# A graph network of 14 aggregation stages: gathered rows split into three bfloat16 parts, three products with a bfloat16 one-hot for each chunk; weighted stages gather 16 tiles and not 18

**Profile.** One profiled execution on the slowest core, in us unless ns is written; L12 is line 12 of the kernel. 1 busy time (PEld: TensorE's weight loads), 2 busy tenths in 40 slices (PEclk: granted clock), 3 DMA queues, 4 the chain that ended last, 5 costly groups with the idle time before them and its releaser, 6 DMA issues.

```text
span 6724.7 us, 71467 instructions
## 1 busy us (share of the span) xinstructions
PE 5667.6 (84%) x25953; PEld 3279.3 (49%) x26124; DVE 2164.9 (32%) x7414; ACT 316.6 (5%) x856; POOL 4810.2 (72%) x4960
## 2 busy tenths in 40 slices
PE   0013260989999999899999999999999999999998
PEld 0011130645655555555555555555555555555555
DVE  8983510223333222222222233222223332222244
ACT  0000000000000000000000000000000000000000
POOL 4787777777767777777577676776767767677676
PEclk9856685999999999999999999999999999999999
DMA  9776140656687767688888888888888888888887
GB/s 368 283 305 216 41 143 7 207 174 199 211 270 218 215 203 220 183 316 288 286 295 284 300 294 289 284 284 297 293 291 292 293 291 288 285 293 291 311 290 238
DMA packets 607097, 1703.88 MB, mean 253 GB/s; under 512 B 133754, under 2 KB 352307, under 8 KB 505208
## 3 DMA queue, kind: packets, MB, share of 16 engines
q1 hardware_dynamic: 341738, 1338.11, 56.9%
q0 software_dynamic: 157616, 240.14, 11.6%
q10 hardware_dynamic: 107388, 120.98, 5.2%
HBM read 1476.66 MB, written 223.40 MB: 253 GB/s over the span
## 4 chain that ended last, share of the span: by engine, by line
PE 64%; POOL 20%; issue 7%; DMA 6%; DVE 3%; POOLq 0%; SPq 0%; ACT 0%; ACTq 0%; DVEq 0%
PE pwide L1121 35%; PE pwide L1117 16%; POOL counts L641 11%; PE pstep L1151 9%; POOL ring_f L685 6%; DMA ring_f<-table,f_src 5%; POOL weights L641 3%; PE pwide L1209 1%; DVE room L1311 1%; DVE lane_val L1316 1%; DVE room L1317 1%; PE pwide L1208 0%; PE pwide L1167 0%; PE pwide L1171 0%; PE pwide L1204 0%
## 5 line engine op out<-in xcount | busy, mean ns | idle before, releaser
L685 POOL DMA_INDIRECT ring_f<-table,f_src x3492 | 3316.8, 950 | 1355.1 <-issue 916.1
L1121 PE MATMUL pwide<-room,acc 128*128 128x512 f32 (+1 forms) x3920 | 1757.5, 588 | 20.7 <-DMA room<-weights 20.7
L1121 PE MATMUL pwide<-room,hcur 128*128 128x512 f32 (+1 forms) x3136 | 1403.1, 587 | 0.0
L1151 PEld LDWEIGHTS pstep<-hot,ring_f 128*128 128x128 f32 x7272 | 997.8, 192 | 680.7 <-issue 541.5
L1692 DVE TENSOR_SCALAR hot<-iota,f_win,f_wgt 128x64 f32<-128x64 f32 x2916 | 734.2, 333 | 1587.2 <-PE pstep L1151 1564.0
L1151 PE MATMUL pstep<-hot,ring_f 128*128 128x64 f32 x7272 | 970.6, 267 | 264.8 <-DMA ring_f<-in_x,f_src 177.5
L641 POOL DMA_INDIRECT counts<-lane_val,lane_idx x725 | 807.2, 1113 | 323.9 <-issue 247.0
L1121 PEld LDWEIGHTS pwide<-room,acc 128*128 128x128 f32 x3920 | 704.4, 191 | 655.9 <-issue 606.4
L1117 PE MATMUL pwide<-room,hcur 128*128 128x512 bf16 (+2 forms) x2622 | 789.9, 368 | 239.8 <-DMA room<-counts 237.0
L1117 PE MATMUL pwide<-room 128*128 128x512 bf16 (+2 forms) x2652 | 971.2, 367 | 2.8 <-issue 0.2
L1121 PEld LDWEIGHTS pwide<-room,hcur 128*128 128x128 f32 x3136 | 561.7, 191 | 503.6 <-issue 463.7
(11 more groups left out here) (331 smaller groups left out, 2427.7 us busy)
## 6 DMA issues: line engine op xcount, KB each, us to landing
room<-weights SPq DMA_DIRECT2D x693, 1024.0 KB
room<-counts SPq DMA_DIRECT2D x495, 512.0 KB
room<-weights SPq DMA_DIRECT2D x162, 768.0 KB
weights<-zz SPq DMA_DIRECT2D x56, 1792.0 KB
counts<-zz ACTq DMA_DIRECT2D x44, 1568.0 KB, 8.4
ring_f<-table,f_src POOLq DMA_INDIRECT x3492
room<-counts SPq DMA_DIRECT2D x100, 384.0 KB
room<-weights SPq DMA_DIRECT2D x63, 512.0 KB
```

What stands on the lines that cost most here:

```text
L685: pool.indirect_dma_start(out=ring_f[:, slot, :], out_offset=None, in_=rows_from[:, :], in_offset=bass.IndirectOffsetOnAxis(ap=f_src[:, c: ...
L1121: ins = pe.matmul(bank[:, 0:w * P], x_of(a)[:, first + o, :], room[:, n % SLOTS, o * w * P:(o + 1) * w * P], start=begins, stop=ends)
L1151: ins = pe.matmul(bank[:, low:low + WIN], row, one, start=begins, stop=ends and not own, skip_group_check=True)
```

**Old kernel.**

- time, median of 3 runs: 6723.45 us (6717.89 to 6725.76)
- the profiled execution: 6726.56 us, its span 6724.7 us
- TensorE busy (matmul / weight load): 5667.6 us, 84% / 3279.3 us, 49%
- VectorE busy: 2164.9 us, 32%
- ScalarE busy: 316.6 us, 5%
- GpSimd busy: 4810.2 us, 72%
- HBM read / written: 1476.66 MB / 223.40 MB

**Task.**

```python
# x (6250, 128); src, dst: 106250 edges sorted by dst; edge_weight (106250,)
agg(h)[n] = sum of h[src[e]] over the edges e with dst[e] == n
x = layernorm(x + sage(relu(sage(x))))     # stages 0, 1: agg / degree, two 128x128 products each
x = layernorm(x + gcn64(x))                # stage 2: agg of 64 columns
x = layernorm(x + gcn(relu(gcn(x))))       # stages 3, 4
h = x
for l in range(3):                         # stages 5 to 13, the weighted ones
    out, y = h @ W[l, 0], h
    for k in (1, 2, 3):
        y = segment_sum(w[:, None] * y[src], dst)       # w = dinv[src] * edge_weight * dinv[dst]
        out = out + y @ W[l, k]
    h = relu(layernorm(h + out + bias[l]) * gamma[l] + beta[l])
x = layernorm(x + h)
```

**Change tried.** The product of gathered rows and one-hot is made in bfloat16. ScalarE writes the rows (times the weight, in weighted stages, where the one-hot held it before) rounded to bfloat16; VectorE subtracts that from the scaled rows, rounds the rest, subtracts again, and writes the third part; it makes the one-hots of three chunks in one operation. TensorE multiplies each of the three parts with the one-hot. The parts have buffers for four batches of three chunks; the ring of gathered rows shrinks from 36 to 24 slots, and a slot is free when VectorE has made the parts, not when TensorE has multiplied. ScalarE and VectorE walk over the beats, and make the parts of a batch SOON = 3 beats ahead of its product. In the weighted stages 16 tiles are sparse and 33 dense (18 and 31 before); so the scattered list has 567 columns, not 532.

```diff
-HOTS = 27
+RS = 24
+PB = 4
...
-QUOTA = [32, 154, 72, 142, 132]
+QUOTA = [34, 164, 77, 152, 140]
...
-FH = 5
+SOON = 3
...
-LATE = Split([4, 4, 4, 4, 2], [4] * 7 + [3], 9, -2, last=2)
+LATE = Split([4, 4, 4, 4], [4] * 7 + [3, 2], 9, -2, last=2)
...
-LISTS.append(Lanes(300, CHUNKS, LATE.ns * P, N))
+LISTS.append(Lanes(265, CHUNKS, LATE.ns * P, N))
...
-        windows = hot[:, :, :].rearrange("p s (h d) -> p (s h) d", d=WIN)
+        shorts = hot[:, :, :].rearrange("p s d -> p (s d)").bitcast(BF16)
+        windows = shorts[:, 0:PB * HB * WIN].rearrange("p (s d) -> p s d", d=WIN)
+        row_low = shorts[:, PB * HB * WIN:PB * HB * (WIN + P)].rearrange("p (s d) -> p s d", d=P)
+        row_high, row_mid = (ring_f[:, RS + i * PB * HB // 2:RS + (i + 1) * PB * HB // 2, :].rearrange(
+            "p s d -> p (s d)").bitcast(BF16).rearrange("p (s d) -> p s d", d=P) for i in range(2))
...
-                        pair, slot = divmod(c, CHP)
-                        if PAIR0[a] + pair > 0:
-                            freed = (PAIR0[a] + pair - 1) * STP + slot
-                            pool.wait_ge(batch_done, freed // HB + 1)
+                        turn, slot = divmod(PAIR0[a] * CHP + c, RS)
+                        if turn:
+                            pool.wait_ge(row_parts_in, ((turn - 1) * RS + slot) // HB + 1)
...
-                for a in range(STG):
-                    for r in range(SPLITS[a].ng):
-                        post(a, r)
+                for a, p in enumerate(SPLITS):
+                    for b in range(-SOON, p.turns[-1] + 2):
+                        for batch in p.batches_at(b + SOON):
+                            high_rows(a, batch)
+                        if not turns_back(KINDS[a]):
+                            for r in p.groups_at(p.ends, b):
+                                sums_out(a, r)
+                        if turns_back(KINDS[a]):
+                            for r in p.groups_at(p.turns, b):
+                                turned_out(a, r)
+                        for r in p.groups_at(p.turns, b - 1):
+                            if KINDS[a] == 2:
+                                hidden_out(a, r)
+                            moved_out(a, r)
+                        if turns_back(KINDS[a]):
+                            for r in p.groups_at(p.ends_turned, b):
+                                sums_out(a, r)
+
+            def high_rows(a, batch):
+                n = BATCH0[a] + batch
+                (turn, slot), at = divmod(n * HB, RS), n % PB * HB
+                if n >= PB:
+                    act.wait_ge(batch_done, n - PB + 1)
+                for i in range(HB):
+                    act.wait_ge(chunk_in[slot + i], (turn + 1) * 16)
+                    if a >= STAGES:
+                        ins = act.activation(row_high[:, at + i, :], ring_f[:, slot + i, :], ACT.Copy,
+                                             scale=f_wgt[:, batch * HB + i:batch * HB + i + 1])
+                if a < STAGES:
+                    ins = act.activation(row_high[:, at:at + HB, :], ring_f[:, slot:slot + HB, :], ACT.Copy)
+                ins.then_inc(row_high_in, 1)
...
-                    pe.wait_ge(hot_built, BATCH0[a] + batch + 1)
+                    pe.wait_ge(row_parts_in, BATCH0[a] + batch + 1)
...
-                pe.wait_ge(chunk_in[i], (PAIR0[a] + pair + 1) * 16)
-                one, row = windows[:, ((BATCH0[a] + batch) * HB + n) % HOTS, :], ring_f[:, i, :]
-                ins = pe.matmul(bank[:, low:low + WIN], row, one, start=begins, stop=ends and not own, skip_group_check=True)
+                at_ = ((BATCH0[a] + batch) * HB + n) % (PB * HB)
+                for k, rows_ in enumerate((row_high, row_mid, row_low)):
+                    ins = pe.matmul(bank[:, low:low + WIN], rows_[:, at_, :], windows[:, at_, :], start=begins and k == 0,
+                                    stop=ends and not own and k == 2, skip_group_check=True)
...
-                    for batch in range(p.batches):
-                        n = BATCH0[a] + batch
-                        if n >= HOTS // HB:
-                            dve.wait_ge(batch_done, n - HOTS // HB + 1)
-                        for i in range(HB):
-                            ins = one_hot(a, batch * HB + i)
-                        ins.then_inc(hot_built, 1)
-                        due(n)
-                for n in range(BATCH0[STG], BATCH0[STG] + FH + 1):
-                    due(n)
-
-            def due(n):
-                for a, p in enumerate(SPLITS):
-                    for r in range(p.ng):
-                        if BATCH0[a] + p.moved_on(r) == n:
+                    for b in range(-SOON, p.turns[-1] + 2):
+                        for batch in p.batches_at(b + SOON):
+                            row_parts(a, batch)
+                        for r in p.groups_at(p.turns, b - 1):
                             post(a, r)
 
-            def one_hot(a, s):
-                pair, c = divmod(s, CHP)
-                to, at = windows[:, (BATCH0[a] * HB + s) % HOTS, :], f_win[:, pair, c:c + 1]
+            def row_parts(a, batch):
+                n, (pair, c) = BATCH0[a] + batch, divmod(batch * HB, CHP)
+                slot, at = n * HB % RS, n % PB * HB
+                rows_, high = ring_f[:, slot:slot + HB, :], row_high[:, at:at + HB, :]
+                mid, low = row_mid[:, at:at + HB, :], row_low[:, at:at + HB, :]
+                if n >= PB:
+                    dve.wait_ge(batch_done, n - PB + 1)
+                places = f_win[:, pair, c:c + HB].rearrange("p (s a) -> p s a", a=1).broadcast_to([P, HB, WIN])
+                nodes = iota[:, 0:WIN].rearrange("p (a d) -> p a d", a=1).broadcast_to([P, HB, WIN])
+                V.tensor_tensor(windows[:, at:at + HB, :], nodes, places, ALU.is_equal)
+                dve.wait_ge(row_high_in, n + 1)
                 if a < STAGES:
-                    return V.tensor_scalar(to, iota[:, 0:WIN], at, None, ALU.is_equal)
-                return V.tensor_scalar(to, iota[:, 0:WIN], at, f_wgt[:, pair * CHP + c:pair * CHP + c + 1],
-                                       ALU.is_equal, ALU.mult)
+                    ins = V.tensor_tensor(rows_, rows_, high, ALU.subtract)
+                else:
+                    for i in range(HB):
+                        ins = V.scalar_tensor_tensor(rows_[:, i, :], rows_[:, i, :],
+                                                     f_wgt[:, batch * HB + i:batch * HB + i + 1], high[:, i, :],
+                                                     ALU.mult, ALU.subtract)
+                then(ins)
+                then(V.tensor_copy(mid, rows_))
+                V.tensor_tensor(low, rows_, mid, ALU.subtract).then_inc(row_parts_in, 1)
```

More of the change, by code:

```diff
@@ L60 @@
 STG = 14
-FH = 5
-assert STP % HB == 0 and HOTS % HB == 0 and 2 * MIX + 4 == CHP
+SOON = 3
+assert STP % HB == 0 and RS % HB == 0 and 2 * MIX + 4 == CHP
 KINDS = [0, 1, 2, 3, 4] + ["hop1", "hop2", "hop3"] * LAYERS
@@ L87, in __init__ @@
         self.turns.append(max(self.order[-1][0] + 1, self.turns[-1] + last))
+        self.ends = [o[0] for o in self.order]
+        self.ends_turned = [max(e, t + 1) for e, t in zip(self.ends, [-1] + self.turns)]
         self.zeros = 7 * (len(dense) - 1) + -(-TILES // (28 if dense[-1] == 1 else 7))
@@ L99, in batches_by, with batches_at, groups_at @@
         return sum(self.beat_of(i) <= beat for i in range(self.batches))
-    def moved_on(self, r):
-        return min(self.batches_by(self.turns[r] + 1), self.batches) + FH
+    def batches_at(self, beat):
+        return [i for i in range(self.batches) if self.beat_of(i) == beat]
+    def groups_at(self, beats, beat):
+        return [r for r in range(self.ng) if beats[r] == beat]
     def group(self, pair):
@@ L158 @@
 WB = SPAN // HB
-assert SPAN % HB == 0 and HOTS * WIN <= (SPAN - 7) * P and SPAN >= MIX + 3 and SPAN >= BODY
+assert SPAN % HB == 0 and PB * HB * (WIN + P) <= 2 * (SPAN - 7) * P and SPAN >= MIX + 3 and SPAN >= BODY
+assert RS + PB * HB <= CHP
 AHEAD_UNITS = 6
@@ L394, in program @@
             "v_begun off_ready fast_rows p_fast v_x in_h fast_go parts_rdy")
-        chunk_in = [sem(f"chunk_in{c}") for c in range(CHP)]
+        chunk_in = [sem(f"chunk_in{c}") for c in range(RS)]
         unit_in = [sem(f"unit_in{i}") for i in range(SLOTS)]
-        (unit_used, hot_built, batch_done, x_rdy, rows_out, z_done, f_zt_ps, f_zt_done, f_h_ps, f_h_done,
+        (unit_used, row_high_in, row_parts_in, batch_done, x_rdy, rows_out, z_done, f_zt_ps, f_zt_done, f_h_ps, f_h_done,
          lin_done, po_done, f_var, f_sd, xo_rdy, fin_rdy, f_chain, f_kept, f_back, f_out) = names(
-            "unit_used hot_built batch_done x_rdy rows_out z_done f_zt_ps f_zt_done f_h_ps f_h_done "
+            "unit_used row_high_in row_parts_in batch_done x_rdy rows_out z_done f_zt_ps f_zt_done f_h_ps f_h_done "
             "lin_done po_done f_var f_sd xo_rdy fin_rdy f_chain f_kept f_back f_out")
```

(41 more changed lines are left out.)

**Predicted.** TensorE was taken to bound the nine weighted stages. From 6723 us, 144 us were subtracted (16 us a stage) and 12 us added for stalls at borders, with 0 for the first five stages: about 6590 us, range 6490 to 6700.

**After the run.** About level: a run takes 0.26% more time than it did.

The time rose to 6741.59 us (median of 12 runs, 6732.99 to 6763.13) from 6726.2 us (12 runs beside them). The ratio is 1.0026, with a 95% interval of 1.0017 to 1.0034. The forecast was 6590 us, range 6490 to 6700. The profiled execution took 6742.86 us, its span 6740.6 us.

The account below looks back on a forecast made before the run.

Parts of the forecast that it names:

- 12 us in all for the stalls: Added at borders because the split stands between a row's landing and its product, in program order with group work: 12 us.
- 0 for the first five stages: First five stages: TensorE's chunk gain of 72 us mostly not collected, counted as 0.
- The rival that the forecast named: VectorE's 8 us group work outlasts four batch buffers: 2 us for 13 groups, nine stages, 234 us; 6825 us; chance 0.16.
- VectorE's work (221 us of splits a stage beside the old): Weighted stages: VectorE's batches of three take 221 us a stage beside its old work and fit in 410 us.
- the price of 2.3 us a batch: VectorE: about 2.3 us a batch of three, from 0.333 us a one-hot; three scaled subtractions are 1.0 of it.
- TensorE's gain there is not collected: First five stages: 720 chunks at 0.10 us gain TensorE 72 us, mostly not collected.
- The reason given: First five stages: 35 extra scatters at 1.29 us cost nearly full GpSimd (155 operations in 200 us) 45 us.
- TensorE's sum: Each weighted stage: 72 us of chunks removed, 35 us of bfloat16 products and 21 us of dense products added.
- the 72 written: TensorE in a weighted stage: the 324 old chunks removed, at 0.22 us each, put at 72 us.
- the net of 16: TensorE in each weighted stage: net -16 us, all on the path, -144 us in nine.
- That TensorE alone bounds a weighted stage: Nine weighted stages: TensorE bounds, busy 434.5 of 450 us, with GpSimd at 323 and VectorE at 148.

**Why the prediction was wrong.**

- **The main cause of the outcome.** The new products and the new cut into tiles are worth 2.6%, and the making of the parts takes all of it back. With ScalarE and VectorE not touching the gathered rows, and TensorE's products unchanged in number and shape, the kernel took 0.9738 of the time before; with the parts made it takes 1.0026. The difference, 2.9% or about 194 us, is the price of the parts as their making is placed. TensorE sees it as waiting: its products wait 213.5 us for the last operation of a split, where they waited 86.2 us for rows of the table. Leaving out VectorE's part of the making alone gives back 127 us (0.9837); the other 67 us are ScalarE's first part, the landing of rows in both engines' program order, and the slots' release after the split, which were taken away together and not one by one.
- **The term that failed.** The forecast allowed 12 us in all for the stalls of a split that stands in program order with the group work, and counted 0 for the first five stages. The changed kernel ends stage 4 80 us later than before, at 2924 us for 2844, and its last stage takes 465 us, not 435, where about 419 (435 less 16) was forecast: 126 us in two places, of the 152 by which the forecast was short. Some of the 80 us belong to the new cut into tiles, which alone ended stage 4 16 us later, 13 of them in stage 0; the new products alone ended stage 4 59 us later. The rival that the forecast named, group work on VectorE that holds up the splits, was the right mechanism for the last stage, with 234 us put on it and a chance of 0.16. It was put on the nine weighted stages alone, and half of the loss lies before them.
- **Why the split fits and still stalls.** The forecast compared VectorE's work (221 us of splits a stage beside the old) with the stage's length and found room. There is room, and the price of 2.3 us a batch was right (2.34): in the last stage VectorE is busy for 310 of 466 us. But both engines work in program order. In one stretch of that stage a group's two layer norms took VectorE from 6330.8 to 6340.5 us, ScalarE waited inside the same group, no gather was late, the next split came 13.3 us after the last, and TensorE stood 6.42 us. With the parts made one beat earlier, and no work removed, that stage fell from 466 to 437 us.
- **The first five stages.** The forecast took 0 for them. That TensorE's gain there is not collected was right for stages 3 and 4 (750 us for 751). The reason given, GpSimd full with 35 more scatters at 1.29 us, was wrong: with the longer list and the new cut alone, stages 1 to 4 took 428, 303, 372 and 379 us, for 425, 303, 372 and 379 before. The stages that lose are 0, 1 and 2 (19, 19 and 43 us), and they lose nearly as much with the products alone (16, 15 and 44 us). Without VectorE's split stages 1 and 2 get 19 and 20 us back; with ScalarE out of it too, stage 2 gets 8 more. The form of the stall differs from the last stage's: making the parts one beat earlier gave back only 4 us in stages 1 to 4 together. In stage 2 ScalarE stands 144 us in all, up to 15.9 us at a time, for rows that have not landed, with group work behind them in its program; that this is what costs the stage is argued, not shown by a run of its own. Letting GpSimd run further ahead of the products with its gathers (nine units of dense work for six) left stage 2 at 345 us. Of stage 2 15 us are left even with the rows off both engines. There TensorE still waits 21.9 us for one-hots, which VectorE made nine batches ahead before and now makes three beats ahead, between group work; no run gave the one-hots their old lead back, so it is not shown that this is all of it.
- **TensorE's sum was right.** A chunk was put at 0.12 us, from 0.22, and the beat's timeline shows 0.11. (324 chunks at 0.22 are 71 us and not the 72 written; the net of 16 stands.) A weighted stage was forecast 16 us shorter. A layer has three weighted stages, its hops. Second hops went from 422 to 405 us on average, with 16 us less of TensorE in stage 6. First hops gained only 9 to 15 us, and the third hops, which end with a layer norm, 9 and 1 us in the first two layers and -30 in the last.
- **That TensorE alone bounds a weighted stage was half right.** The forecast read GpSimd's 323 busy us of 450 as room. But the kernel before issues 324 gathers on end, 0.95 us of work and 0.30 us of gap each, so the 341 operations of that window fill 426 us. 405 us of gathers plus 22 us at the border are the 427 us of a stage. The run with the new products and 18 tiles shows it: TensorE had 399 us of work in stage 6, and the stage took 437, with no pause between its gathers. That the second hops gained their 17 us is owed to the 16 tiles and their 288 gathers: with the new products and 18 tiles they took 438 us. The two halves of the change belong together: alone they cost 2.7% and 1.1%, together 0.3%.
- **The clock.** The stalls cost twice. In the last stage the granted clock was 0.94 (0.98 before, and 0.98 with the rows taken off both engines), and TensorE needed 405 us for what it did in 387 us in the run with the rows off both. Around the wait of 6.42 us the granted clock was 1.00 in the 13 us up to 6338, 0.50 from 6341 to 6347 us (the lower of TensorE's two levels, 1.2 GHz for 2.4), and 0.99 behind it. The first products after the wait start 0.05 us apart (two from 6344.12 to 6344.22), those before it 0.03 us (two from 6335.47 to 6335.53).

**What to carry to other kernels.**

A faster product that needs its operand prepared puts an engine that works in program order between the DMA and TensorE. Ask not whether the preparation fits into the engine's idle share, but how long the longest uninterrupted piece of other work on that engine is, and whether lead and buffers cover it plus one preparation; here a lead of three beats of 2.9 us did not cover 10 us of group work and 3.6 us of making the next parts. And look at whether gathers run on end before TensorE is called the limit: the stage in which TensorE was busy for 99% (417 of 421 us) was as full on GpSimd, whose busy time of 308 us leaves out the 0.30 us before each of 324 gathers.

**What the runs showed of the hardware that was not expected.**

- A bfloat16 product of 64 columns with its own 128x128 weight load costs 0.029 us when nine follow each other (4309.73 to 4309.99), against 0.11 us for each of the two float32 records of a chunk before. With the dense products around it, a chunk's three bfloat16 products cost 0.11 us, half of the 0.22 us of its float32 product.
- VectorE's split makes GpSimd's gathers slower: 978 to 986 ns on average in every run with the split, 950 to 953 in every run without it. In the trace of the changed kernel, the 858 gathers of the weighted stages that overlap neither the batch's one-hots nor an operation of the split took 0.947 us on average, and the 61 that overlap its last subtraction and no other of these took 1.040 us. That mean hides two kinds: 17 of the 61 took 1.2 to 1.3 us, and the median is 0.945 us. The 264 that overlap only a scaled subtraction, which also reads two operands of SBUF, took 0.943 us. The Trainium skill, "SBUF — State Buffer", section "SBUF: two separate sides", says that GpSimd cannot write the descriptors of its DMAs while VectorE runs an operation in a two-port mode, and that an operation of VectorE with two inputs in SBUF blocks GpSimd only where GpSimd reads SBUF. The last subtraction has two such inputs, and the trace agrees in direction for it, with up to 0.35 us on a gather and not the whole 0.56 us of the subtraction; for the scaled subtraction it shows no delay. Which of the two rules acts here is not shown. Three per cent is little, but with 18 tiles gathered it is 12 us of every weighted stage (416 us of gathers for 404).
- The scatter list of 567 columns in place of 532 comes with a first gather of stage 0 that is 9 us later (1178 us with the tiles alone, 1169 with the products alone, on one chip). What of its making does that was not looked into.
